# A decoder layer on one core: the steps at both ends of cross-attention rearranged

## Chip, core and metric

The kernel runs on one core of a Trainium2 chip. The metric is device time in microseconds (us) of one launch, the median of three runs. Engines are written as in the profile: PE (TensorE matmul, PEld its weight loads), DVE (VectorE), ACT (ScalarE), POOL (GpSimd) and SP (SyncE), which here only issues DMAs. A name with q (SPq, POOLq) is the engine's sequencer.

## The reference

One decoder layer on x of 2 x 512 rows by 512, with a context of 2 x 1024 rows: `x += self_attention(norm(x))`, `x += cross_attention(norm(x), ctx, mask)`, `x += ffn(norm(x))`. What matters here:

```
# cross-attention: query projection and output projection work on integers
def linear(x, w, b):                       # _w8a8_linear
    sx = max(max|x| per row / 127, 1e-8);  qx = clip(round(x / sx), -127, 127)
    sw = the same per output row of w;     qw likewise
    return (qx @ qw.T) * sx * sw + b
q = linear(x, wq, bq)                      # 16 heads of 32
attn = softmax(q @ k.T / sqrt(32) + mask)  # per head, 512 x 1024 per batch
x = x + linear(attn @ v, wo, bo)
# feed-forward: rows in 8 bits, weights in three values (-1, 0, 1)
y = norm(x); s = 127 / max|y| per row; qy = round(y * s) / s
h = silu(qy @ gate.T) * (qy @ up.T);  h = rms_norm(h) * ln_weight;  x = x + quantised(h) @ down.T
```

## The kernel before

Rows lie on the 128 partitions. The 1024 rows make eight tiles, four per batch (`TB = 4`). The program is a row of blocks; at a block's end every engine drains its queue and signals, and no engine starts the next block before all have. Inside a block each engine has its own list of instructions, in the order in which the code of that engine issues them, and semaphores are the only ties between them. Three blocks are touched.

**The query block** (`cross_queries_block`, from line 1036). It normalises x, makes integers of it (POOL, L1142), turns it (PE, L1101) and multiplies it with the query weights (PE, L1113). The result is eight tiles of 128 head channels x 512 rows, batch 0 first. For each of them DVE scales the product into `t1` (`scaled`, L1205), ACT adds the bias and rounds to the matmul's format, the high part (`high`, L1161), and DVE takes the rest, the low part (`low`, L1211). Both parts go to DRAM (SP, L1088), two stores of 256 KB per tile. High and low lie in a ring of four places, which borrows the memory of `xprobsT`; so `high` of tile i waits until the stores of tile i - 4 have landed (L1160). SP's list is: query weights, first keys (four DMAs, 2 MB), the two halves of the first mask (1 MB each), first values (0.5 MB), then the stores of tiles 0 and 1, a wait for the stores of tile 0, the load of the first queries (`load_queries`, four DMAs of 256 KB, L1018), and the other twelve stores. On ACT `high` of tiles 0 to 3 alternates with the evacuation of batch 1's turned rows; tiles 4 to 7 follow.

**Cross-attention** (`cross_attention_block`, from line 1250). It works in four groups of four units; a unit is four heads (a "quad", `qq`) and half of a batch's rows. A unit has eight items of 128 rows x 1024 context rows. A planner (`Plan`) gives each engine the same row of slots x: scores of an item on PE in slot x, mask and row maximum on DVE (L1552) one later, exponential on ACT (L1489) two later, transposes on PE (L1419) with their copies on ACT and DVE (L1500, L1563) from ten later, weighted values (L1435) eleven later, then the unit's output is turned back and scaled (L1577). Slots are only an order; nothing keeps time but the semaphores. SP loads the next quad's queries, keys and values (after all stores of the query block have landed, L1331), POOL turns the feed-forward's weights into three values in 24 pieces (L1351 to L1356) after it has seen both mask halves.

In the last group, from slot `PER` = 32 on, batch 0's output projection runs beside the last unit: integers of the output turned (PE, L1452, slots 32 and 33), evacuated (ACT, L1505), multiplied (PE, L1460, slots 34 and 35), scaled back (DVE, L1606, slots 35 to 38), added to x (POOL, L1385), and the statistics of the new rows taken (DVE, L1691, slots 36 to 39). Then come the variances (slot 40), 1/sqrt by POOL's power (L1705), one Newton step and the scales (DVE, slot 41), and the normalised rows: tiles 0 and 1 by ACT (L1510), 2 and 3 by POOL (L1389), slot 43. ACT loads the table for Silu in slot 38.

**The tail** (`tail_block`, from line 1744) holds the rest of the output projection and the whole feed-forward. It begins on ACT with rounding tiles 4 and 5 (`round_out`, L987), on DVE with batch 0's row maxima and scales (L2046, L1720 to L1725), on POOL with the rounding of batch 0's rows (L1998), which waits for these scales, and on SP with the loads of the three-valued weights, turned on the way (L1667). PE turns tiles 4 and 5 (L1824), multiplies them (L1832), turns batch 0's rows (L1842) and then starts the 32 steps of gate and up products (L1854, L1860).

Of the kernel before, what the change touches and what calls it, by code (L numbers as in the profile page):

```python
# [17 lines left out]
F32 = mybir.dt.float32  # L18
# [1017 lines left out]
def cross_queries_block(k, qd, w8, t0):  # L1036
# [5 lines left out]
    RING = 4  # L1042
    with ExitStack() as c:  # L1043
# [11 lines left out]
        t1 = k.sb("scaled_queries", [P, RING, 512], F32, c)  # L1055
        staging = t0.PT[:, :, :, :].rearrange("p a b c -> p (a b c)").bitcast(F32R)
        qst = [staging.rearrange("p (s i c) -> p s i c", s=2, i=RING)[:, part] for part in range(2)]
# [18 lines left out]
        def _(sp):  # L1076
# [5 lines left out]
            t0.load_mask(sp, 0, 1)  # L1082
            t0.load_values(sp, 0, 0)
            for i, (b, oc) in enumerate(queries):
                sp.wait_ge(s["lo"], i + 1)
                for part in range(2):
                    heads = qd[2 * b + oc // 2, part, 4 * (oc % 2):4 * (oc % 2) + 4]
                    sp.dma_start(heads.rearrange("h d t -> (h d) t"), f32(qst[part][:, i % RING, :]))\  # L1088
                        .then_inc(stored[i % RING], 16)
# [56 lines left out]
        def _(act):  # L1146
# [24 lines left out]
            for i in range(KC):  # L1171
                high(i)
                evacuate(TB + i)
            for i in range(KC, NQ):
                high(i)

        @block.vector
        def _(dve):
# [18 lines left out]
            def scaled(i):  # L1197
# [5 lines left out]
                if i >= RING:  # L1203
                    dve.wait_ge(s["lo"], i - RING + 1)
                nc.vector.scalar_tensor_tensor(t1[:, i % RING, :], b32[turn % 4][:, :], sw[:, oc:oc + 1],  # L1205
                                               sxb[:, b * T:b * T + T], ALU.mult, ALU.mult).then_inc(s["free32"], 1)

            def low(i):
                b, oc = queries[i]
                dve.wait_ge(s["hi"], i + 1)  # L1210
                nc.vector.scalar_tensor_tensor(qst[1][:, i % RING, :], t1[:, i % RING, :], bqx[:, oc:oc + 1],  # L1211
                                               f32(qst[0][:, i % RING, :]), ALU.add, ALU.subtract).then_inc(s["lo"], 1)
# [37 lines left out]
def cross_attention_block(k, O, w8, t0, tern, rw):  # L1250
# [21 lines left out]
    with ExitStack() as c:  # L1272
# [20 lines left out]
        NORMED = 9  # L1293
# [48 lines left out]
        def _(pool):  # L1342
# [895 lines left out]
```

## Time and profile before

| | |
|---|---|
| runs before | 1029.35, 1031.14, 1032.35 us; median 1031.14 |
| the profiled execution | 1029.93 us, of which the span of instructions is 1027.9 |
| query block | about 574.7 to 610.5 us of the span |
| cross-attention | 610.7 to 911.1 us |
| tail | 911.2 us to the end |
| busy | PE 89%, DVE 69%, ACT 57%, POOL 30% |

Times in the rows are us from the span's start, durations us or, where marked so, ns. A row of the timeline is start, length, engine, line, operation, output<-input, count, and in brackets how long the engine was idle before it and what it waited for. The granted clock (PEclk) is a share of full speed; 0.50 is the lower of TensorE's two levels.

### The profile page before, as it was taken

The page shows a single profiled execution, that of the slowest core. Times are in us where ns is not written, and L with a number is a line of the kernel's source. Part 1 is how long each engine was busy: PE and PEld are TensorE (multiplying, and loading weights), DVE is VectorE, ACT ScalarE, POOL GpSimd, SP SyncE. Part 2 cuts the span into 40 slices and gives each one's busy share as a digit, 9 for nine tenths or more (in the row PEclk, how much of TensorE's full clock was granted, in tenths as well). Part 3 has the DMA queues.
Part 4 walks back from the last instruction along what each step waited for, and adds up shares of the span by engine and source line. Part 5 has one row for each costly group of instructions (what it writes and reads, how often), then busy time and mean ns, then how long its engine had stood idle before and what let it go on. Part 6 is the DMA issues. An engine that isn't in the chain of part 4 may idle for free. (4 is left out here: it accounts for less than half of the span.)

```text
span 1027.9 us, 17035 instructions
## 1 busy us (share of the span) xinstructions
PE 917.6 (89%) x5600; PEld 675.4 (66%) x5614; DVE 710.3 (69%) x1606; ACT 585.5 (57%) x1187; POOL 313.1 (30%) x227
## 2 busy tenths in 40 slices
PE   6987876798999899989998539999999999968898
PEld 5865665686888788878877425666666666633444
DVE  3422663677776777767675658888888889656894
ACT  3337141455454444635452438887888888657774
POOL 0113000000000000000000208888988989336750
PEclk9999888999999999999999878999999999989999
DMA  5899642102100200101000599787598651058001
GB/s 177 277 386 331 192 113 82 42 1 62 32 1 1 71 20 0 37 24 31 0 11 1 143 309 233 196 192 181 180 263 183 167 163 53 1 117 171 1 11 72
DMA packets 94292, 116.36 MB, mean 113 GB/s; under 512 B 32672, under 2 KB 61984, under 8 KB 94112
## 3 DMA queue, kind: packets, MB, share of 16 engines
q1 hardware_dynamic: 85216, 83.72, 30.1%
q0 software_dynamic: 9024, 31.99, 9.7%
q8 instruction: 28, 0.46, 0.2%
q14 instruction: 24, 0.20, 0.1%
HBM read 83.18 MB, written 26.21 MB: 106 GB/s over the span
## 5 line engine op out<-in xcount | busy, mean ns | idle before, releaser
L1552 DVE CUSTOM_DVE_ANT_0 xprobs<-xscore,mask_half 128x1024 f32<-128x1024 f32 x128 | 155.3, 1215 | 3.6 <-PE xscore L1406 3.6
L1142 POOL TENSOR_SCALAR norm<-norm,row_inv_scale 128x512 f32<-128x512 f32 x8 | 5.4, 696 | 484.2 <-DVE row_inv_scale L1189 484.2
L1489 ACT ACTIVATE xprobs<-xprobs,xneg_max 128x1024 f32<-128x1024 f32 x128 | 146.2, 1143 | 3.0 <-DVE xneg_max L1552 3.0
L1419 PE MATMUL xtrans<-identity,xprobs 128*128 128x128 f32 x1024 | 135.2, 275 | 3.3 <-ACT xprobs L1489 1.1
L1419 PEld LDWEIGHTS xtrans<-identity,xprobs 128*128 128x128 f32 x1024 | 118.1, 141 | 25.2 <-ACT xprobs L1489 7.6
L808 ACT ACTIVATE probsT_hi<-trans_bank 128x128 fp32r<-128x128 f32 (+3 forms) x128 | 55.3, 432 | 134.0 <-PE trans_bank L726 74.8
L1563 DVE COPY xprobsT<-xtrans 128x512 f32<-128x512 f32 x128 | 88.4, 690 | 41.8 <-issue 23.1
L1406 PE MATMUL xscore<-packed_k,packed_q 128*128 128x512 f32 x256 | 97.9, 467 | 14.5 <-PEq L1043 13.3
L1500 ACT ACTIVATE xprobsT<-xtrans 128x512 f32<-128x512 f32 x128 | 76.5, 597 | 58.7 <-PE xtrans L1419 57.1
L798 ACT ACTIVATE probs<-probs,neg_max 128x512 f32<-128x512 f32 (+3 forms) x128 | 71.9, 562 | 44.4 <-DVE neg_max L895 41.6
L1352 POOL TENSOR_SCALAR ffn_weight_rows<-ffn_weight_rows 128x1024 f32<-128x1024 f32 x24 | 87.4, 3644 | 2.2
L1406 PEld LDWEIGHTS xscore<-packed_k,packed_q 128*128 128x128 f32 x256 | 40.5, 198 | 68.8 <-issue 59.9
L86 PE MATMUL proj_bank<-normT_hi,qk_weights_hi 128*128 128x512 f32 x160 | 67.0, 419 | 20.5 <-DVE qk_weights_lo L854 20.5
L1435 PE MATMUL xout_bank<-xprobsT,quad_v 128*32 128x256 f32 x1024 | 81.8, 391 | 1.0 <-DVE xprobsT L1563 1.0
L901 DVE RECIPROCAL inv_denominator<-denominator 128x1 f32<-128x1 f32 x128 | 20.4, 159 | 84.7 <-PE score_bank L88 73.2
L1355 POOL TENSOR_SCALAR ffn_weight_ternary<-ffn_weight_rows 128x1024 bf16<-128x1024 f32 x24 | 66.6, 2776 | 23.7 <-DMA ternary_wg<-ffn_weight_ternary 9.7
L914 DVE TENSOR_TENSOR probsT_lo<-trans_bank,probsT_hi 128x128 fp32r<-128x128 f32 (+3 forms) x128 | 62.2, 486 | 12.4 <-ACT probsT_hi L808 10.8
L87 PE MATMUL proj_bank<-normT_lo,qk_weights_hi 128*128 128x512 f32 x160 | 65.6, 410 | 0.0
L88 PE MATMUL proj_bank<-normT_hi,qk_weights_lo 128*128 128x512 f32 x160 | 65.6, 410 | 0.0
L895 DVE CUSTOM_DVE_ANT_0 probs<-score_bank,causal 128x512 f32<-128x512 f32 (+3 forms) x128 | 60.6, 473 | 3.4 <-PE score_bank L88 3.1
L726 PE MATMUL trans_bank<-identity,probs 128*128 128x128 f32 x320 | 55.9, 273 | 0.7 <-DVE probsT_lo L914 0.6
L86 PE MATMUL proj_bank<-o_weights_hi,attn_outT_hi 128*128 128x512 f32 x128 | 51.7, 404 | 4.8 <-DVE x L934 3.4
(245 smaller groups left out, 2159.0 us busy)
## 6 DMA issues: line engine op xcount, KB each, us to landing
packed_k<-keys_split SPq DMA_DIRECT2D x32, 512.0 KB, 12.9
packed_q<-queries_split SPq DMA_DIRECT2D x32, 256.0 KB, 6.1
keys_split<-key_hi SPq DMA_DIRECT2D x16, 256.0 KB, 4.6
keys_split<-key_lo SPq DMA_DIRECT2D x16, 256.0 KB, 5.2
ctx_rows<-in_wg POOLq DMA_DIRECT2D x8, 512.0 KB, 9.1
ctx_rows<-in_wu POOLq DMA_DIRECT2D x8, 512.0 KB, 7.9
values_scratch<-value_out SPq DMA_DIRECT2D x16, 256.0 KB, 2.3
ctx_rows<-in_wd POOLq DMA_DIRECT2D x8, 512.0 KB, 7.5
```

Source lines behind the costliest of these rows:

```text
L86: nc.tensor.matmul(out, stat_hi, mov_hi, start=start, stop=False)
L87: nc.tensor.matmul(out, stat_hi, mov_lo, start=False, stop=False)
L798: nc.scalar.activation(sl, sl, ACT.Exp, bias=nmax[:, h % 2, i:i + 1], scale=-1.0, accum_out=den[:, h % 2, i:i + 1]).then_inc(s["exp_done"], 1)
L1352: chain.link(nc.gpsimd.tensor_scalar(w, w, -ROUND, 1.0, ALU.add, ALU.min))
L1355: chain.link(nc.gpsimd.tensor_scalar(wtern[:, :], w, -1.0, None, ALU.max))
L1406: last = nc.tensor.matmul(p_s[i % 2][:, n * 512:n * 512 + 512], qp[qq][:, h, q0:q0 + P], kp[qq][:, h, n * 512:n * 512 + 512], start=True, ...
L1419: last = nc.tensor.transpose(p_t[hp][:, h2, t * P:t * P + P], S[u % 2][:, (2 * hp + h2) * HT + t, lb * P:lb * P + P], k.ident[:, :])
L1435: last = nc.tensor.matmul(p_o[u % 2][32 * h:32 * h + 32, 0, :], vp[qq][:, lb, 32 * h:32 * h + 32], PT[:, lb % 4, h, :], start=lb == 0, sto ...
L1489: nc.scalar.activation(sl, sl, ACT.Exp, bias=nmax[:, u % 2, i:i + 1], scale=-1.0, accum_out=den[:, u % 2, i:i + 1]).then_inc(s["exp"], 1)
L1500: nc.scalar.activation(PT[:, lb % 4, 0:2, :], p_t[0][:, :, :], ACT.Copy).then_inc(s["ev_a"], 1)
L1552: nc.vector.tensor_tensor_reduce(S[u % 2][:, i, :], p_s[i % 2][:, :], mask[UNITS[u][1]][:, i % HT, :], -1.0, BIG, ALU.add, ALU.min, nmax[: ...
L1563: nc.vector.tensor_copy(PT[:, lb % 4, 2:4, :], p_t[1][:, :, :]).then_inc(s["ev_v"], 1)
```

## The change

Two changes at once.

*Query block.* The staging has eight places, one per tile: four in `xprobsT` as before and four in a new buffer `late_queries`. ACT no longer waits for stores before `high`. SP issues the second mask half and the first values after all stores, and no longer loads the first queries; ACT does, after `high` and the evacuation of tile 3, behind a wait for the stores of tile 0. The ring of `t1` stays at four. In cross-attention DVE waits for all stores before the first item of the first group's second unit.

*End of cross-attention.* POOL's last step is the addition to x. The root is ACT's Sqrt (its table loaded in slot 36) and DVE's reciprocal, with the Newton step as before. ACT normalises all four tiles. The batch's row maxima and scales (DVE) and the rounding of tiles 4 and 5 (ACT) move from the tail's start into the end of this block; Silu's table is loaded at ACT's very end. The output products of tiles 0 to 3 and what follows have new slots.

```diff
             t0.load_keys(sp, 0, 0)
             t0.load_mask(sp, 0, 0)
-            t0.load_mask(sp, 0, 1)
-            t0.load_values(sp, 0, 0)
             for i, (b, oc) in enumerate(queries):
                 sp.wait_ge(s["lo"], i + 1)
...
-                if i == 1:
-                    sp.wait_ge(stored[0], 2 * 16)
-                    t0.load_queries(sp, 0, 0)
+            t0.load_mask(sp, 0, 1)
+            t0.load_values(sp, 0, 0)
...
                 act.wait_ge(s["free32"], turn_of["q", oc, b] + 1)
-                if i >= RING:
-                    act.wait_ge(stored[i % RING], i // RING * 2 * 16)
-                nc.scalar.activation(qst[0][:, i % RING, :], t1[:, i % RING, :], ACT.Identity,
+                nc.scalar.activation(qst(0, i), t1[:, i % 4, :], ACT.Identity,
...
             for i in range(KC):
                 high(i)
                 evacuate(TB + i)
+            act.wait_ge(stored[0], 2 * 16)
+            t0.load_queries(act, 0, 0)
             for i in range(KC, NQ):
                 high(i)
...
-        NORMED = 9
+        OUT_TR, OUT_MM = {0: (0, 1), 1: (2, 3)}, {1: (0, 1), 2: (2, 3)}
+        OUT_EV = {0: (0, 1), 1: (2, 3)}
+        DEQUANT, STATS = {2: (0, 1), 3: (2, 3)}, {3: (0,), 4: (1,), 5: (2, 3)}
+        ROOT_TABLE, VARIANCES, ROOT, NORMED = 4, 6, 6, 7
+        NORMALISE = {8: (0, 1), 9: (2, 3)}
+        ROW_MAX, ROW_SCALES = {9: (0, 1), 10: (2, 3)}, 11
+        PAIR_MAX, PAIR_ROUND = 8, 11
...
-            rw.root(pool, 0)
-            pool.wait_ge(l["rstd"], 1)
-            for t in range(2, TB):
-                nc.gpsimd.tensor_scalar(out_rows(O, t), k.X[:, t, :].rearrange("p (a b c) -> p a b c", a=2, b=2),
-                                        rw.rstd[:, t:t + 1], rw.nbias[:, t:t + 1], ALU.mult,
-                                        ALU.add).then_inc(l["y_pool"], 1)
...
+                    if x == PER + ROOT_TABLE:
+                        nc.scalar.activation(warm[:, :], k.round[:, :], ACT.Sqrt)
+                    if x == PER + ROOT:
+                        act.wait_ge(l["var"], 1)
+                        nc.scalar.activation(rw.tmp[:, 0:TB], rw.var[:, 0:TB], ACT.Sqrt).then_inc(l["root"], 1)
+                    for t in NORMALISE.get(x - PER, ()):
+                        normalise(t)
+                    if x == PER + PAIR_ROUND:
+                        round_out(TB)
+                        round_out(TB + 1)
             pipe.slots(act, slot)
+            act.wait_ge(l["root"], 1)
+            nc.scalar.activation(warm[:, :], k.round[:, :], ACT.Silu)
...
+                if isinstance(turn[0], int) and group(turn) == 0 and u == 1 and i == 0:
+                    for stored in t0.stored:
+                        dve.wait_ge(stored, t0.all_stored)
...
+                if x == PER + NORMED:
+                    dve.wait_ge(l["root"], 1)
+                    chain.link(nc.vector.reciprocal(rw.rstd[:, 0:TB], rw.tmp[:, 0:TB]))
+                    rw.norm_scales(dve, chain, 0)
+                if x == PER + PAIR_MAX:
                     dve.wait_ge(s["out"], ONE + GROUPS * NU - 1)
                     out_maximum(TB)
                     out_maximum(TB + 1)
...
+                for t in ROW_MAX.get(x - PER, ()):
+                    row_maximum(t)
+                if x == PER + ROW_SCALES:
+                    for part in range(3):
+                        rw.row_scales(dve, chain, 0, part)
```

The keys of the tables are slots after `PER`, the values tiles. In `tail_block` the lines that did these steps are gone: `round_out(TB)` and `round_out(TB + 1)` on ACT, the four `row_maximum(t)` and `rw.row_scales(dve, chain, 0, part)` on DVE.

## Rows read from the trace of the kernel before

**Rows 1.** The page, part 1: busy us and share of the span.
```profile
PE 917.6 (89%) x5600; PEld 675.4 (66%) x5614; DVE 710.3 (69%) x1606; ACT 585.5 (57%) x1187; POOL 313.1 (30%) x227
```
**Rows 2.** Windows: from:to, length, busy us per engine, PEclk, DMA share, GB/s.
```profile
575.70:590.50 14.80, 7.55 (x42) 5.88 (x44) 10.79 (x29) 10.72 (x17) 5.42 (x8) 0.77 1.00 234
...
600.40:605.40 5.00, 0.00 (x0) 0.00 (x0) 2.06 (x4) 0.54 (x1) 0.00 (x0) 0.64 1.06 259
605.40:611.50 6.10, 0.59 (x2) 0.53 (x3) 1.50 (x2) 2.22 (x3) 0.39 (x3) 0.50 1.05 405
...
907.00:911.00 4.00, 0.00 (x0) 0.00 (x0) 0.00 (x0) 0.00 (x0) 0.00 (x0) 0.75 0.00 0
```
**Rows 3.** Timeline of SP's DMA issues in the query block.
```profile
577.80 1.35 SPq L1033 DMA_DIRECT2D mask_half<-in_mask  x2
...
590.59 3.46 SPq L1088 DMA_DIRECT2D queries_split<-xprobsT  x4
598.90 1.74 SPq L1018 DMA_DIRECT2D packed_q<-queries_split  x4
600.69 9.63 SPq L1088 DMA_DIRECT2D queries_split<-xprobsT  x12
```
**Rows 4.** Timeline of ACT and DVE in the query block.
```profile
593.21 0.67 ACT L1153 ACTIVATE norm_intT<-xq_trans_bank,minus_round 128x512 bf16<-128x512 f32 x1
...
595.04 0.75 DVE L1205 SCALAR_TENSOR_TENSOR scaled_queries<-xq_bank,weight_scale,row_scale_bcast 128x512 f32<-128x512 f32 x1 [1.23 <-PE xq_bank L1113]
595.71 0.74 DVE L1211 SCALAR_TENSOR_TENSOR xprobsT<-scaled_queries,xq_bias,xprobsT 128x512 fp32r<-128x512 f32 x1
...
598.97 0.72 ACT L1161 ACTIVATE xprobsT<-scaled_queries,xq_bias 128x512 fp32r<-128x512 f32 x1 [5.09 <-DMA queries_split<-xprobsT]
...
608.72 0.75 DVE L1211 SCALAR_TENSOR_TENSOR xprobsT<-scaled_queries,xq_bias,xprobsT 128x512 fp32r<-128x512 f32 x1 [0.49 <-ACT xprobsT L1161]
```
**Rows 5.** Landing: values issued at 579.19, then second quad's last keys issued at 616.8.
```profile
DMA to landing us min/median/max: 18.4/18.4/18.4
...
DMA to landing us min/median/max: 18.3/18.3/18.3
```
**Rows 6.** Timeline: SP's second quad load, and PE's first item of that quad.
```profile
613.20 1.97 SPq L1018 DMA_DIRECT2D packed_q<-queries_split  x4
...
638.47 0.73 PE L1406 MATMUL xscore<-packed_k,packed_q 128*128 128x512 f32 x2
```
**Rows 7.** POOL's drain at the end of cross-attention (L1272) and the tail (L1762), ns.
```profile
L1272 POOLq DRAIN  x1: 5514/5514/5514, 905.4 to 905.4; - x1
...
L1762 POOLq DRAIN  x1: 1111/1111/1111, 995.6 to 995.6; - x1
```
**Rows 8.** Timeline of the end of cross-attention.
```profile
891.39 0.74 DVE L1606 SCALAR_TENSOR_TENSOR xattn_out<-xscore,xout_scale,oss_out_weight_and_scale 128x512 f32<-128x512 f32 x1
...
897.64 1.28 ACT L1533 ACT_TABLE_LOAD   x1
...
898.93 0.20 ACT L1533 ACTIVATE warm<-round 128x1 f32<-128x1 f32 x1
...
905.35 1.52 POOL L1389 TENSOR_SCALAR xattn_out<-x,rstd,neg_mean_rstd 128x512 f32<-128x512 f32 x2 [1.63 <-DVE neg_mean_rstd L1712]
...
905.49 1.51 ACT L1510 ACTIVATE xattn_out<-x,neg_mean_rstd,rstd 128x512 f32<-128x512 f32 x2
```
**Rows 9.** Timeline of the tail's start.
```profile
911.22 1.52 ACT L987 ACTIVATE xattn_out<-xattn_out,round,xout_inv_scale 128x512 f32<-128x512 f32 x2 [4.22 <-PEq L1272]
911.23 2.46 DVE L2046 TENSOR_REDUCE row_scale<-xattn_out 128x1 f32<-128x512 f32 x4 [4.68 <-PEq L1272]
912.09 1.97 PE L1824 MATMUL transpose_bank<-identity,xattn_out 128*128 128x128 f32 x8 [6.00 <-ACT xattn_out L987]
...
914.67 2.70 POOL L1998 TENSOR_SCALAR xattn_out<-xattn_out,row_scale 128x512 f32<-128x512 f32 x4 [7.80 <-DVEq L1726]
...
919.11 1.03 PE L1854 MATMUL gate_bank<-ffn_weightsT,norm_intT 128*128 128x512 bf16 x4
```
**Rows 10.** Issues 913:915 (page part 6's form): the weights' landing.
```profile
ffn_weightsT<-ternary_wu SPq DMA_TRANSPOSE x1, 5.3
```

More of the change, by code:

```diff
@@ L1054, in cross_queries_block, with qst @@
         minus_round = k.sb("minus_round2", [P, 1], F32, c)
-        t1 = k.sb("scaled_queries", [P, RING, 512], F32, c)
-        staging = t0.PT[:, :, :, :].rearrange("p a b c -> p (a b c)").bitcast(F32R)
-        qst = [staging.rearrange("p (s i c) -> p s i c", s=2, i=RING)[:, part] for part in range(2)]
+        t1 = k.sb("scaled_queries", [P, 4, 512], F32, c)
+        staging = [t0.PT[:, :, :, :].rearrange("p a b c -> p (a b c)").bitcast(F32R).rearrange("p (s i c) -> p s i c", s=2,
+                                                                                               i=4),
+                   k.sb("late_queries", [P, 2, 4, 512], F32R, c)]
+        def qst(part, i):
+            return staging[i // 4][:, part, i % 4, :]
         bt = [k.ps(f"xq_trans_bank{i}", [P, 512], F32, c) for i in range(4)]
@@ L1474, in slot @@
                 if isinstance(g, int) and g == GROUPS - 1:
-                    if PER <= x < PER + 2:
-                        transpose_out(2 * (x - PER))
-                        transpose_out(2 * (x - PER) + 1)
-                    elif PER + 2 <= x < PER + 4:
-                        project_out(2 * (x - PER) - 4)
-                        project_out(2 * (x - PER) - 3)
+                    for t in OUT_TR.get(x - PER, ()):
+                        transpose_out(t)
+                    for t in OUT_MM.get(x - PER, ()):
+                        project_out(t)
             pe.sem_inc(s["back"], ONE)
@@ L1506, in evacuate_out, with round_out @@
                                      ACT.Identity, bias=rw.minus_round[:, 0:1]).then_inc(l["ev"], 1)
+            def round_out(t):
+                act.wait_ge(l["o_inv"], 1)
+                rows = out_rows(O, t)
+                round_product(nc, rows, k.soinv[:, t:t + 1], rows, k).then_inc(l["o_int"], 1)
             def normalise(t):
@@ L1528, in slot @@
                 if isinstance(g, int) and g == GROUPS - 1:
-                    if PER <= x < PER + 2:
-                        evacuate_out(2 * (x - PER))
-                        evacuate_out(2 * (x - PER) + 1)
-                    if x == PER + NORMED - 3:
-                        nc.scalar.activation(warm[:, :], k.round[:, :], ACT.Silu)
-                    if x == PER + NORMED + 2:
-                        normalise(0)
-                        normalise(1)
+                    for t in OUT_EV.get(x - PER, ()):
+                        evacuate_out(t)
+                    if x == PER + ROOT_TABLE:
[8 more added lines that the diff above has]
+                        round_out(TB + 1)
             pipe.slots(act, slot)
+            act.wait_ge(l["root"], 1)
+            nc.scalar.activation(warm[:, :], k.round[:, :], ACT.Silu)
         @block.vector
@@ L1609, in dequantise_out, with row_maximum @@
                                                ALU.mult).then_inc(l["o_t1"], 1)
+            def row_maximum(t):
+                dve.wait_ge(l["y_there"], t + 1)
+                chain.step(nc.vector.tensor_reduce(rw.xs[:, t:t + 1], out_rows(O, t), AX.XYZ, ALU.max,
+                                                   apply_absolute_value=True))
             def batch0_rows(x):
@@ L1623, in batch0_rows @@
                     assert chain.n == TB + 2
-                if 0 <= x - PER - 3 < TB:
-                    dequantise_out(x - PER - 3)
-                if 0 <= x - PER - 4 < TB:
-                    rw.statistics(dve, chain, x - PER - 4)
-                if x == PER + NORMED - 1:
-                    rw.variances(chain, 0)
+                for t in DEQUANT.get(x - PER, ()):
+                    dequantise_out(t)
+                for t in STATS.get(x - PER, ()):
+                    rw.statistics(dve, chain, t)
+                if x == PER + VARIANCES:
+                    rw.variances(chain, 0)
+                if x == PER + NORMED:
[3 more added lines that the diff above has]
+                if x == PER + PAIR_MAX:
                     dve.wait_ge(s["out"], ONE + GROUPS * NU - 1)
```

39 lines of the change are left out of this document (12 added, 27 removed).

## The prediction

> **What bounds the kernel now.** I read the page first: PE is busy 89% of the span, so over the long stretches every engine waits for PE [rows 1]. The change touches two short stretches in which it doesn't: the block that makes cross-attention's queries (574 to 610 us) and the end of cross-attention (883 to 911 us). A time saved there moves everything behind it, as long as no transfer and no other engine comes late.
>
> In the query block the SP row shows the order: masks, values, the first four stores, a pause, the first queries' load, twelve more stores in 9.63 us [rows 3]. ACT and DVE show what stood still: ACT writes tile 4 only at 598.97, after 5.09 us idle for the first stores, though its `t1` was there at 595.79 (595.04 + 0.75), and DVE's last step ends at 609.47 [rows 4]. The cause is the ring of four staging places: tile i waits for the stores of tile i - 4, and these lie behind the loads. PE did nothing from 600.4 to 610.9: 0.59 us busy in the two windows that end at 611.5 [rows 2]. The stretch's end is SP's last issue (600.69 + 9.63 = 610.32), after which the next block starts; all others had waited for it.
>
> At the other end, the windows show 4.00 us, 907 to 911, with no engine at work [rows 2]. The block's own instructions say why: GpSimd's drain starts at 905.4 and takes 5.514 us, so to 910.95, while POOL's last instruction ended at 905.35 + 1.52 = 906.87 and ACT's at 907.00 [rows 7, 8]. So 4.1 us of drain are paid after all work is done. In the tail, where POOL's drain starts with its last instruction too, it takes 1.111 us [rows 7]. I don't know why this one is longer; what counts is that it begins to run out only after POOL's last instruction.
>
> **The query block.** Removed: ACT's waits for the ring, and SP's wait for the first stores with the four loads behind it. Moved: the second mask and the first values from ahead of the stores to behind them; the load of the first queries to ACT, behind its tile 3, before tile 4.
> *When are the first stores there?* Until 590.5 the queue moved 14.8 us x 234 GB/s = 3.46 MB [rows 2], which is the query weights (0.5 MB), the keys (2 MB) and the first mask (1 MB). Now the stores of tile 0 queue behind 1.5 MB more; afterwards they are next. SP issues them at 590.59 to 591.4 as before. Two stores are 0.5 MB, at 405 GB/s 1.3 us; with about 2 us for a landing I get 594.5 instead of 598.9. ACT ends its evacuation at 593.21 + 0.67 = 593.88, so it waits about 0.6 us. Bounds: 593.9 (no wait) and 598.9 (nothing gained).
> *ACT's four issues.* SP's take 1.74 us [rows 3]; no row shows ACT issuing a DMA. I take SP's price: 594.5 to 596.3. Tile 4 was possible from 595.8, so 0.5 us late. Behind ACT's wait are its four `high` steps, and DVE's `low` steps wait for those.
> *The last four tiles.* DVE needs 0.66 us start to start (595.04 to 595.71 [rows 4]) for a `scaled` or a `low`, so 1.33 us per tile: `low` of tile 4 ends at 597.8, 5 at 599.1, 6 at 600.5, 7 (which waits for ACT's 0.72) at 601.4, against 609.47.
> *SP.* Its last pair of stores is then issued 601.4 to 602.3, second mask and values (1.35 / 2 + 0.5) by 603.6. But the transfers are near their limit: with the queries' load among them the engines moved 259 GB/s, with stores alone 405 [rows 2]. From 594.5: 1 MB of load, about 4.4 us, and ten stores (2.56 MB), 6.3 us, so all has landed near 606, and SP's issues are held back when much is outstanding (before, twelve took 9.63 us, waits included). I take 604.3 for the end; bounds 603.4 and 607.8 (below). So the block ends 6.0 us earlier; bounds 2.5 and 6.9.
> *What is late next?* The first queries: 1 MB issued by 596.3, sharing with 1 MB of stores at 259 GB/s, there at about 602.5: before 604.3. The second mask is needed eight score tiles on (616), the values at 621; both should land by 611. The second quad's keys and queries were issued from 613.20, the last keys landed 18.3 us after an issue at 616.8, at 635.1, and PE reaches them at 638.47 [rows 5, 6]. SP now issues them after the last store has landed, 606 to 607, behind 1.5 MB: about 3 us of the 6.5 us lead are lost, landing near 632, need near 632.5. Tight, but it fits. DVE's added wait for the stores stands before that eighth tile, ten us after they landed: nothing. The granted clock was 0.64 and then 0.50, the lower of its two levels, in PE's pause [rows 2]; I let it fall again and come back as long after the start as now: no change.
>
> Beside this stands a rule of the Trainium skill. "DMA: Bandwidth & Descriptors", section "Issuing engines are not separate DMA queues", says that DMAs of any issuing engine share the same 16 engines and interleave, and that a second issuer saves issue time only. The rows bear on it so far that 4 MB of stores and 1 MB of loads stay what they were; if the second queue gave only SP's issue time, that is rival B.
>
> **The end of cross-attention.** Added inside: on PE the first product one slot earlier (the sum of its work is the same); on ACT a Sqrt table and a root of 4 columns in place of POOL's power, all four normalisations instead of two (each 0.76), the two roundings (1.52) that the next block begins with, and the Silu table at the very end; on DVE a reciprocal and, from the next block, four row maxima (2.46) and the scale steps (about 0.9, from 913.69 to POOL's start) [rows 8, 9].
> I set the slots out with these durations. PE is full to about 897 either way. The dequantisations start 1.4 us earlier (890.0 for 891.39), the additions on POOL end at 896.5, variances at 899.7, root 900, scales 901.5; tile maxima of the next pair to 903.9; ACT normalises 901.8 to 905.4; DVE's row maxima 904.5 to 906.9, scales to 907.8, last unit scaled to 908.2. ACT: last unit out 905.4, roundings to 907.3, Silu table 1.28 + 0.20 to 908.8. POOL's drain runs from 896.5 and is hidden even at 5.5 us. So the block ends at 908.9 and the next starts 2.1 us earlier (909.05 for 911.2).
> In the next block PE started at 912.09, behind the first rounding; now at once, so 2.9 us earlier in the same time axis, and POOL rounds its rows at 909.1 in place of 914.67. PE's first product was at 919.11, right behind its transposes. Its weights had landed 5.3 us after an issue at about 913.3 (the second of SP, 2.1 us behind the first at 911.2), at 918.6 [rows 9, 10]; SP can issue them only 2.1 us earlier, landing 916.5. Product then at 916.6: 2.5 us gained, 2.1 from the block's end and 0.4 of slack. Bounds: 0 (DVE's longer list ends as late as the drain did) and 4.1 (all of the drain).
>
> A second rule, on ScalarE. Its table load took 1.28 us, ran without an idle note before it and was followed at once by an ACTIVATE at 898.93 [rows 8]. "ScalarE: Activation LUTs" of the Trainium skill, section "What ACT_TABLE_LOAD costs", gives about 1.38 us of drain on top, 2.66 in all. With it ACT would end at 910.2 and the tail would gain 1.1 instead of 2.5; this trace speaks against it, and I go by the trace.
>
> **Sum.** 6.0 + 2.5 = 8.5 us. The profiled execution took 1029.93 us (span 1027.9 and 2.0 around it), so 1021.4. The median of the runs before lies 1.2 us higher, so I forecast 1022.5 us.
>
> **Rivals.**
> A, the forecast: both stretches pay, 1020 to 1025. Chance 0.66.
> B, the stores of tile 0 come as late as before (598.9), because the bytes and not the order decide. ACT then issues to 600.7, tile 4 at 600.7, DVE ends at 605.5, SP at 607.8: 2.5 us gained, 1026.1. For it: 405 GB/s of stores looks like a limit. Against: mask and values really were ahead of them. Chance 0.14.
> C, the end doesn't pay: DVE got 3.4 us of work before its last step, and if the maxima wait for ACT the block ends at 911 again. 6.0 us gained, 1025.1. Against: the earlier dequantisations give 1.4 us back. Chance 0.08.
> B and C together give 1028.6, no change: 0.08 (with smaller mishaps).
> D, slower. The mask, the values and then the second quad's loads come one behind the other. Behind a full queue the values took 18.4 us [rows 5]; issued at 603.6 they land at 622, and if the second quad's loads, which took 21.9 us from first issue to last landing, get their turn only then, they land at 644 against a need at 632.5. PE stands 11.5 us, 3.0 more than all that is gained: 1034.1. It decides from a landing past 641. Against: those 18.4 us were behind 3.5 MB, and here 1 to 1.5 MB are outstanding. Chance 0.04.
>
> About 0.3%, 3.1 us, is what a measurement here can tell from no change. Faster by more (under 1028.0): A, B, C and a little of the pair, 0.88. Within: 0.08. Slower: 0.04. Range 1018.5 to 1028: the upper bounds together give 1029.9 + 1.2 - 11.0 = 1020.1, less some noise and a clock that stays up in PE's shorter pause before the feed-forward; the upper end takes in B and C each alone.
>
> **What would show it.** In the query block: ACT's first `packed_q` issue near 594.5, no ring wait, DVE's last step near 601.4, PE's first score near 604.5. At the second quad: no wait of PE for `packed_k` (D if there is). At the end: POOL's last work is an addition near 896.5 + shift, its drain ends early, the last drain is ACT's or DVE's, and the gap with no engine at work shrinks from 4.0 us to under 1. In the feed-forward: PE's first product right at the landing of the first weights, 7.5 us after the block's start. Wrong if ACT's issues take several us each, if SP's stores are held back past 606, or if PE waits anywhere in cross-attention's loop where it didn't.

## The result, and the profile after

The changed kernel takes 1021.27 us (1020.47 to 1023.74, five runs) against 1031.14 (1029.35 to 1032.35). The ratio is 0.9916, 95% interval 0.9895 to 0.9937: faster, by 0.8%. The profiled execution took 1021.23 us, of which the span is 1019.2.

Comparing five moments of the two traces gives a ledger of the 8.7 us by which the span shrank (us from each span's start):

| stretch | before | after | gained |
|---|---|---|---|
| start to query block (unchanged code) | 574.75 | 573.69 | 1.1 |
| query block to PE's first score | 36.16 | 30.95 | 5.2 |
| first score to PE's first turning of batch 0's output (slot 32) | 271.78 | 272.00 | -0.2 |
| from there to the tail's start | 28.49 | 25.93 | 2.6 |
| tail | 116.63 | 116.55 | 0.1 |

The first line has nothing to do with the change. The start of the query block varied from 573.7 to 577.6 in the twelve profiles of this kernel's versions, so in what follows I compare, beside the whole time, "the stretch" from the query block's start to PE's first score, and "the end" from slot 32 to the tail's start.

First the page's part 1. Busy times are almost those of [rows 1]: the work is the same, the idle time is less.
```profile
PE 918.9 (90%) x5600; PEld 678.1 (67%) x5614; DVE 710.0 (70%) x1607; ACT 587.8 (58%) x1192; POOL 310.2 (30%) x224
```
The timeline of SP's queue around the query block, against [rows 3, 6] (start, length, queue, line, operation, count):
```profile
589.50 6.68 SPq L1091 DMA_DIRECT2D queries_split<-xprobsT  x8
597.10 5.49 SPq L1091 DMA_DIRECT2D queries_split<-late_queries  x8
602.63 0.65 SPq L1033 DMA_DIRECT2D mask_half<-in_mask  x1
603.33 0.72 SPq L1029 DMA_DIRECT2D quad_v<-values_scratch  x1
...
607.23 3.28 SPq L1018 DMA_DIRECT2D packed_q<-queries_split  x4
610.55 1.85 SPq L1024 DMA_DIRECT2D packed_k<-keys_split  x4
```
The timeline of ACT and then DVE in the same stretch, against [rows 4]:
```profile
592.12 0.67 ACT L1154 ACTIVATE norm_intT<-xq_trans_bank,minus_round 128x512 bf16<-128x512 f32 x1
593.36 2.16 ACTq L1018 DMA_DIRECT2D packed_q<-queries_split  x4
595.57 1.33 ACT L1160 ACTIVATE late_queries<-scaled_queries,xq_bias 128x512 fp32r<-128x512 f32 x2 [2.78 <-DVE scaled_queries L1206]
...
599.09 0.72 ACT L1160 ACTIVATE late_queries<-scaled_queries,xq_bias 128x512 fp32r<-128x512 f32 x1 [0.60 <-DVE scaled_queries L1206]
...
593.95 0.75 DVE L1206 SCALAR_TENSOR_TENSOR scaled_queries<-xq_bank,weight_scale,row_scale_bcast 128x512 f32<-128x512 f32 x1 [1.23 <-PE xq_bank L1114]
...
598.97 1.62 DVE L1212 SCALAR_TENSOR_TENSOR late_queries<-scaled_queries,xq_bias,late_queries 128x512 fp32r<-128x512 f32 x2
```
The idle note of 5.09 us for stores is gone. The bracket of 2.78 names DVE, but that idle time is the wait for the first stores (landed at 593.3) and the four issues of 2.16 us. DVE ends at 600.59 (598.97 + 1.62) and SP at 604.05. Between the two nothing computes, so the block's end is still SP's. SP was behind by then: from tile 5 on it issued without a pause (598.42 to 602.59), and tile 7's two stores, ready at 600.59, went out only from 601.26 (timeline of SP):
```profile
601.26 1.33 SPq L1091 DMA_DIRECT2D queries_split<-late_queries  x2
```

The end of cross-attention and the tail's start, timeline of all engines, against [rows 8, 9]:
```profile
887.54 2.50 POOL L1393 TENSOR_TENSOR x<-x,xattn_out 128x512 f32<-128x512 f32 x2 [0.61 <-DVE xattn_out L1620]
...
887.88 1.28 ACT L1537 ACT_TABLE_LOAD   x1
...
893.39 0.20 ACT L1540 ACTIVATE newton<-variance 128x4 f32<-128x4 f32 x1 [1.58 <-DVE variance L1726]
...
897.32 1.51 ACT L1515 ACTIVATE xattn_out<-x,neg_mean_rstd,rstd 128x512 f32<-128x512 f32 x2
...
898.10 2.46 DVE L1627 TENSOR_REDUCE row_scale<-xattn_out 128x1 f32<-128x512 f32 x4
...
899.31 1.51 ACT L987 ACTIVATE xattn_out<-xattn_out,round,xout_inv_scale 128x512 f32<-128x512 f32 x2
...
900.83 1.28 ACT L1548 ACT_TABLE_LOAD   x1
...
901.58 0.42 DVE L1591 TENSOR_TENSOR xattn_out<-xout_bank,xinv_den 128x256 f32<-128x256 f32 x1 [0.21 <-DVE row_scale L1752]
...
902.13 0.20 ACT L1548 ACTIVATE warm<-round 128x1 f32<-128x1 f32 x1
...
902.57 2.22 SPq L1694 DMA_TRANSPOSE ffn_weightsT<-ternary_wg  x1
...
902.64 2.69 POOL L2023 TENSOR_SCALAR xattn_out<-xattn_out,row_scale 128x512 f32<-128x512 f32 x4 [12.59 <-POOLq L1273]
...
902.78 1.94 PE L1851 MATMUL transpose_bank<-identity,xattn_out 128*128 128x128 f32 x8 [2.88 <-PEq L1273]
...
905.04 3.02 PE L1859 MATMUL out_bank<-oss_out_weight_and_scale,ffn_hidden 128*128 128x512 bf16 x7 [0.33 <-issue]
...
910.41 1.03 PE L1881 MATMUL gate_bank<-ffn_weightsT,norm_intT 128*128 128x512 bf16 x4
```
The drains at the block's end, against [rows 7] (ns min/median/max, then the start):
```profile
L1273 POOLq DRAIN  x1: 5816/5816/5816, 888.3 to 888.3; - x1
L1273 ACTq DRAIN  x1: 3312/3312/3312, 899.0 to 899.0; - x1
```
A drain is issued ahead of its engine's work, so its length alone says little: what counts is its end against the end of the last work. GpSimd's last addition ends at 890.04 and its drain at 888.32 + 5.82 = 894.14, again 4.1 us later, but now 8 us before anything needs it. The last drain is ACT's (899.04 + 3.31 = 902.35), hard behind its table load and warm-up. Before, the corresponding end was GpSimd's.

Windows of both places, against [rows 2] (from:to, length, busy of PE, PEld, DVE, ACT and POOL, PEclk, DMA share, GB/s):
```profile
600.00:602.00 2.00, 0.00 (x0) 0.00 (x0) 0.60 (x1) 0.00 (x0) 0.00 (x0) 0.64 1.06 404
602.00:604.50 2.50, 0.00 (x0) 0.00 (x0) 0.00 (x0) 0.05 (x1) 0.05 (x2) 0.50 1.05 406
...
614.00:619.00 5.00, 4.76 (x15) 2.69 (x14) 3.23 (x6) 3.63 (x8) 4.92 (x2) 0.50 1.09 213
619.00:624.00 5.00, 5.00 (x38) 3.53 (x36) 4.04 (x8) 3.70 (x8) 4.58 (x5) 0.80 1.04 212
...
899.90:902.50 2.60, 0.00 (x1) 0.00 (x0) 1.79 (x7) 2.40 (x4) 0.00 (x0) 0.70 0.00 0
902.50:907.00 4.50, 3.90 (x13) 2.45 (x15) 2.04 (x5) 1.37 (x2) 2.69 (x4) 0.50 0.74 145
```
The 4 us with no engine at work are gone: in the 2.6 us before the block's end ACT and DVE work. The clock was down to 0.50 after both of PE's pauses, as before.

Behind the query block the transfers are at their limit and move only 213 GB/s from 614 on. That isn't new; a window of the kernel before:
```profile
622.00:626.00 4.00, 3.95 (x14) 2.78 (x14) 1.51 (x4) 2.80 (x6) 3.66 (x4) 0.54 1.07 211
```
What is new is that PE needs their results earlier. The timeline of PE has its first item of the second quad, against [rows 6], at:
```profile
632.53 0.73 PE L1408 MATMUL xscore<-packed_k,packed_q 128*128 128x512 f32 x2
```
It bears no wait, but that quad's last keys landed at 631.7. The lead of 3.4 us before (635.1 against 638.47) is 0.8.

### The profile page after: what moved, and what is told of

Same layout as the page of the kernel before. It is cut to its first block and busy times, and to the rows that moved or that the text cites. A ratio compares the mean times of both kernels' runs of the same rounds, so it can differ in the third digit from the quotient of the medians.

```text
span 1019.2 us, 17037 instructions
## 1 busy us (share of the span) xinstructions
PE 918.9 (90%) x5600; PEld 678.1 (67%) x5614; DVE 710.0 (70%) x1607; ACT 587.8 (58%) x1192; POOL 310.2 (30%) x224
## 5 line engine op out<-in xcount | busy, mean ns | idle before, releaser
L1363 POOL TENSOR_SCALAR ffn_weight_ternary<-ffn_weight_rows 128x1024 bf16<-128x1024 f32 x24 | 66.6, 2774 | 24.6 <-DMA ternary_wg<-ffn_weight_ternary 10.3
```

What stands on the lines that cost most here:

```text
L1363: chain.link(nc.gpsimd.tensor_scalar(wtern[:, :], w, -1.0, None, ALU.max))
```

## The experiments

Each kernel has a short name: q_only and t_only (one part alone), early_loads (second mask and values ahead of the stores again), sp_queries (SP issues the first queries' load), ring_wait (waits of the ring of four put back), late_loads and keys_first (two later orders of the loads), weights_later (GpSimd's loads later), change_again (the changed kernel unaltered), pool_late (a late GpSimd instruction) and drains (a small kernel by itself).

### The parts by themselves

One kernel with the query block's part alone, one with the end of cross-attention alone.

`query part alone:  before.py with the diff of cross_queries_block and the added DVE wait`

> The change to the query block alone (with DVE's wait for the stores), the end of cross-attention as before. If the two parts are independent and the gain lies where the spans of before and after differ, the stretch from the query block's start to PE's first score is 5.2 us shorter and the whole 5 to 6 us: about 1025.5. A rival is that the early start is given back later at the second quad's loads (PE waiting at its ninth unit item pair): then the gap between PE's first score and the output transposes of the last group grows by over 1 us and the gain is under 4.

`end alone:  before.py with the diff of cross_attention_block's last group and of the tail`

> The change to the end of cross-attention alone. My forecast's second term: 2.5 us, 2.1 of it at the block's end, so about 1028.6. GpSimd's drain must end before the other engines' work. If the two parts help one another, this and the query part alone sum to clearly less than the 8.7 us of both.

Measured: query part 1025.64 us, ratio 0.9959 (0.9944 to 0.9973); end 1027.08 us, ratio 0.9969 (0.9955 to 0.9983). By stretches the query part takes 29.75 us to the first score and leaves the end at 28.5; the end alone leaves 36.05 there and takes 25.93, the very number of the whole change. The parts add up within the noise: 4.1 and 3.1 in thousandths make 7.2, against 8.4 measured for both (6.3 to 10.5) and 7.5 in the repetition below. That the query block gained 6.4 us here and 5.2 in the whole change tells how far one profile of this stretch may be off: about 1 us. The query part alone also had a short wait of PE that the whole change had not, by the list of waits (us in total, times, longest):
```profile
PE xscore L1407 <- DMA packed_k<-keys_split: 1.6, 1, 1.6
```
This is the place of rival D, with a seventh of its price.

### Order or bytes (rival B)

```diff
             t0.load_mask(sp, 0, 0)
+            t0.load_mask(sp, 0, 1)
+            t0.load_values(sp, 0, 0)
             for i, (b, oc) in enumerate(queries):
...
-            t0.load_mask(sp, 0, 1)
-            t0.load_values(sp, 0, 0)
```

> The changed kernel, but second mask and first values go out ahead of the stores again. The step of my forecast under test: the first stores landed early (593.3) because 1.5 MB less lay ahead of them. If so, they land near 598 again, ACT issues the first queries from there, DVE's last low part comes at about 604.7 instead of 600.6, and the block ends about 2 us later than in the changed kernel (1023.3). The rival, that bytes and not their order set the end: SP's last issue stays within 0.5 us of 604.0, since the same 6.5 MB are to be moved, and the time doesn't change.

Measured: 1023.34 us, ratio 0.9936 (0.9921 to 0.9951). The timeline of ACT's queue, then SP's:
```profile
599.57 1.79 ACTq L1018 DMA_DIRECT2D packed_q<-queries_split  x4
...
602.95 4.55 SPq L1093 DMA_DIRECT2D queries_split<-late_queries  x8
```
The block began at 574.84, so the queries' load was issued 24.7 us into it, against 19.7 in the changed kernel and 24.15 before (598.90 - 574.75). With 1.5 MB ahead of them the first stores are as late as before. In the eight other profiles in which ACT issues this load it goes out 19.5 to 20.8 us into the block, so the order decides, and B falls. The stretch takes 33.25 us, 2.3 more than in the changed kernel: that is what the order is worth there. The loop got 0.8 us of it back (271.20 us against 272.00), and the ratios alone don't separate the two kernels, since their intervals overlap.

### Who issues the first queries' load

```diff
                     sp.dma_start(...).then_inc(stored[i % 4], 16)
+                if i == 1:
+                    sp.wait_ge(stored[0], 2 * 16)
+                    t0.load_queries(sp, 0, 0)
...
-            act.wait_ge(stored[0], 2 * 16)
-            t0.load_queries(act, 0, 0)
```

> The changed kernel, but SP issues the first queries' load again, after the stores of tile 1 and behind its own wait for the stores of tile 0 (eight staging places and the late mask and values kept). If ACT's queue saves only issue time, the first stores land as in the changed kernel (near 593.4), SP's list gets 1.7 to 2.2 us longer, but with its stores held back by the transfers anyway the block ends under 1 us later: 1021.3 to 1022.3. A rival is that SP's wait holds back the stores of tiles 2 and 3 (due at 592.1): then DMA idles for a while and the block ends 2 us later or more.

Measured: 1021.64 us, ratio 0.9925 (0.9901 to 0.995); stretch 31.33 us, 0.4 more than the changed kernel, which one profile can't tell from nothing. SP issued the load at 593.57 in 1.76 us, right when the first stores were there, and ACT's tile 4 then followed undelayed at 595.17. The move to ACT's queue is the part of the change that brings little. What it saves SP in issuing, it costs ACT in 2.16 us between its tiles.

### The ring of four

```diff
                 act.wait_ge(s["free32"], turn_of["q", oc, b] + 1)
+                if i >= 4:
+                    act.wait_ge(stored[i % 4], 2 * 16)
```

> The changed kernel with ACT's waits of the ring of four put back (before the high part of tile i it waits for the stores of tile i - 4; memory as in the changed kernel). The stores of tiles 0 to 3 landed at 593.3, 594.6, 595.9 and 602.1 there. Theory: the first three cost nothing any more because the stores land early; only tile 7 waits, from 599.1 to 602.1, so DVE's last part comes near 603.7, SP's last pair of stores at 603.7 to 604.6, mask and values to 606: 2 us late, 1023.3. Rival: the ring was the whole cause, then most of the 5 to 6 us of the query block come back (1026).

Measured: 1025.95 us, ratio 0.9955 (0.994 to 0.9969); stretch 32.86 us, 1.9 more. Timeline of ACT:
```profile
604.59 0.72 ACT L1162 ACTIVATE late_queries<-scaled_queries,xq_bias 128x512 fp32r<-128x512 f32 x1 [4.02 <-DMA queries_split<-xprobsT]
```
Tiles 4 to 6 found their stores landed, only the last tile waited, 4.02 us, for the stores of tile 3. DVE's last step came 30.4 us after the block's start instead of 26.9, so 3.5 later; but the block's end only 1.9 later. In the changed kernel SP was behind and ended 3.45 us after DVE. Here it had paused for 3.3 us, its last two stores took 0.80 us instead of 1.33, and it ended 1.9 us after DVE; its timeline:
```profile
606.12 0.80 SPq L1091 DMA_DIRECT2D queries_split<-late_queries  x2
```
The whole time is 1026, where the rival had it, and not the 1023.3 of the theory. But of what this profile has over the changed kernel's, 2.0 us lie ahead of the block and 1.2 behind its first score, and only 1.9 in the stretch: the stretch bears out the theory, the whole time is not explained. Order (2.3), eight places (1.9) and issuer (0.4) make 4.6 of the 5.2 us; they overlap, and each is the difference of two single profiles, so the sum is a guide and no proof.

### Second mask and values later still, and the second quad's keys first

```diff
-            t0.load_mask(sp, 0, 1)                  # end of the query block
-            t0.load_values(sp, 0, 0)
...
+            t0.load_mask(sp, 0, 1)                  # start of cross-attention
+            t0.load_values(sp, 0, 0)
+            t0.load_keys(sp, 0, 1)                  # only in the second kernel
```

> The changed kernel with second mask and first values issued by SP at the start of cross-attention instead of at the end of the query block. The block then ends with SP's last store, 1.4 us earlier (PE's first score at 603.2 for 604.6). If the second quad's keys stay on time, 1.4 us faster than the changed kernel: 1019.9. But they landed only 0.8 us before PE wanted them there, and 1.6 us after in the run of the query part alone: as the keys' transfer depends on the bytes before it, not on the block's start, most of the 1.4 us should turn into PE's wait for packed_k; then the time is that of the changed kernel within 0.7 us.

> As late_loads, and SP issues the second quad's keys (2 MB, which wait for no store) right behind the values, before it waits for the stores. The engines then have work from 604 on instead of a gap, and the keys should land 3 us earlier, near 628: PE never waits for packed_k, and the 1.4 us stay: 1019.9, and less spread between runs than the changed kernel. Rival: the keys ahead of them delay the second quad's queries (1 MB) to past 631 and PE waits for these.

Measured: 1023.28 us, ratio 0.9937 (0.9915 to 0.9959), without the keys; 1026.14 us, ratio 0.9961 (0.994 to 0.9981), with them, where 1019.9 was expected. The first shortened the stretch to 29.08 us, 1.9 less than the changed kernel, yet its profiled span is 1019.6 against 1019.2. Its block began 0.8 later, its attention loop lost 0.9, its tail 0.7. In the loop PE waited for the second quad's keys:
```profile
PE xscore L1408 <- DMA packed_k<-keys_split: 0.6, 1, 0.6
```
With the keys issued ahead of the second queries it was these that came late:
```profile
PE xscore L1408 <- DMA packed_q<-queries_split: 3.0, 1, 3.0
```
The time between the landing of the last store and that of the second quad's last load is 23.3 us in late_loads, 26.0 in keys_first and 24.6 in the changed kernel (607.1 to 631.7), but 26.9 in the changed kernel's repetition below; differences of this size are scatter. Neither order took PE's wait away: the other order only picked which of the two loads PE waits for.

### GpSimd's weight loads out of the way, beside the changed kernel again

```diff
         @block.gpsimd
-            load(0)                                 # 512 KB each, ahead of the waits for the two mask halves
-            load(1)
...                                                  # the two waits
+            load(0)
+            load(1)
```

It also has the later mask and values of late_loads.

> The changed kernel with the second mask and first values issued at the start of cross-attention (as in late_loads), and with GpSimd's first two loads of feed-forward rows (512 KB each) issued after its two mask steps instead of ahead of them. Theory one, the second quad's keys are kept waiting by other transfers in flight: 1 MB less competes ahead of them, the query block keeps the 1.9 us that late_loads won (29.1 us instead of 31.0), TensorE's wait of 0.6 us for the second quad's keys goes, and GpSimd's later chain is hidden by its slack; the time is 1 to 1.5 us under the changed kernel's of the same call. Rival, the same bytes land in the same time whatever their order, or GpSimd's chain of row loads becomes late for the feed-forward part: the difference to the changed kernel is under 0.5 us, or a wait on GpSimd shows in the feed-forward part.

> The changed kernel once more, unaltered, so that the other run of this call has it beside it. Expected: its ratio to the kernel before as measured first, 0.990 to 0.994, and its stages within 0.3 us of the first profile's: query block 31.0 us, end of cross-attention 25.9 us. If the medians of single runs scatter by more than the effects in question, its time will be off by up to 2 us with the stages unchanged, the difference lying ahead of the query block.

Measured side by side: 1022.70 us (1021.90 to 1026.23), ratio 0.9926 (0.9905 to 0.9947), for the first; 1023.59 us (1020.73 to 1026.65), ratio 0.9925 (0.9904 to 0.9946), for the unaltered changed kernel. The medians differ by 0.9 us, which these runs can't tell from nothing (both spread over 4 us or more). By stages the theory behind the first falls: the stretch took 30.34 us and not 29.1, and the wait that was to go is still there. Timeline of POOL, and the list of PE's waits:
```profile
612.90 1.51 POOL L1354 DMA_DIRECT2D ffn_weight_rows<-in_wg  x2 [8.25 <-DMA mask_half<-in_mask]
```
```profile
PE xscore L1408 <- DMA packed_k<-keys_split: 0.6, 1, 0.6
```
GpSimd issued its megabyte 8 us later, and the keys landed 23.4 us after the last store, as in late_loads, with the same wait of 0.6.

The repetition shows the two changed stages as firm and the rest as loose: query block 31.04 us (30.95), end 25.93 (25.93), while the profiled span was 1024.9. Of the 5.7 us more, 2.9 lie ahead of the query block, 2.2 in the loop and 0.5 in the tail. In the loop a wait shows that the first profile had not, at PE's first item of the second quad:
```profile
636.96 0.73 PE L1408 MATMUL xscore<-packed_k,packed_q 128*128 128x512 f32 x2 [1.46 <-DVE xneg_max L1566]
```
The bracket names DVE, but the step that PE needs from it had ended by 634.8; what came last were the keys, landed at 636.84, 0.12 us before PE began, as much as in five of the variants whose lists name the keys (q_only, pool_late, ring_wait, late_loads, weights_later). So the cover that I forecast at 0.5 us is at times a wait of 1.5 us, in the changed kernel itself. Both series of the changed kernel together have a median of 1023.2 us (eleven runs).

### A late GpSimd instruction, and what its drain costs

The changed kernel with one tiny GpSimd instruction that waits for the last scaled output:

```diff
                 nc.gpsimd.tensor_tensor(...)        # POOL's additions, its last work so far
+            pool.wait_ge(s["out"], ONE + GROUPS * NU)
+            nc.gpsimd.memset(spot[:, :], 0.0)       # 128 x 1
```

> The changed kernel with one more POOL instruction at the very end of cross-attention: a memset of 128x1 (0.1 us) that waits for DVE's last scaling. If GpSimd's drain costs 4.1 us after its last instruction whatever that was, the next block starts at about 906.4 instead of 902.6, 3.9 us later, and the time is about 1025. If the long drain came of heavy two-input work or the power just before it, the memset's drain is under 0.5 us and the time changes by less than that.

Measured: 1027.71 us, ratio 0.9969 (0.9953 to 0.9984). Timeline, then the drain at the block's end:
```profile
906.59 0.10 POOL L1397 MEMSET spot<- 128x1 f32 x1 [12.08 <-DVE xattn_out L1594]
```
```profile
L1273 POOLq DRAIN  x1: 4179/4179/4179, 906.6 to 906.6; - x1
```
The end takes 29.89 us instead of 25.93. The memset lies beside ACT's last step and is over at 906.69; the drain ends at 910.77, 4.08 us later, and the tail waits for it. So what it costs follows from GpSimd working last, not from what it does there. The whole time is 2.7 us above the expected 1025: PE also waited 3.4 us for the second quad's keys in this execution, one more instance of the thin cover.

What the drain's length depends on was measured by itself, in a kernel of 139 us that leaves the whole layer out and only copies x through. Its blocks give GpSimd a few DMAs and additions, each awaited:

```
block    GpSimd's list
L36      4 additions
L44      1 DMA, 16 additions
L54      8 DMAs, 16 additions
L65      1 DMA, 16 additions, memset
L76      4 additions
L84      16 additions, behind a DMA that SP issued
```

> A kernel of its own that leaves all of the layer out and only copies x: six blocks in which GpSimd works alone, to read the length of its drain after its last instruction. In order: four additions of 128x512; one DMA issued by GpSimd, waited for, then sixteen additions (20 us); eight such DMAs and sixteen additions; one DMA, sixteen additions and a memset of 128x1; four additions again; a DMA issued by SP, waited for, then sixteen additions. In the layer the drain ran 4.1 us past the last instruction in cross-attention, where GpSimd issues 49 DMAs, and not measurably in the query block and the tail, where it issues none. Theory: a block in which GpSimd issued a DMA, however long ago, pays about 4 us (blocks two, three and four), the others under 0.1 us. Rival: it depends on the number of DMAs (block three longer than two), or not on DMAs at all.

Measured, the drains of these blocks:
```profile
L36 POOLq DRAIN  x1: 34/34/34, 15.1 to 15.1; - x1
...
L44 POOLq DRAIN  x1: 124/124/124, 37.0 to 37.0; - x1
...
L54 POOLq DRAIN  x1: 701/701/701, 80.9 to 80.9; - x1
...
L65 POOLq DRAIN  x1: 268/268/268, 103.3 to 103.3; - x1
...
L76 POOLq DRAIN  x1: 53/53/53, 108.4 to 108.4; - x1
...
L84 POOLq DRAIN  x1: 34/34/34, 129.4 to 129.4; - x1
```
The theory of a fixed 4 us in any block with a DMA falls: one DMA makes 124 - 34 = 90 ns, eight make 667 ns, 83 each, though all had landed and 16 additions lay between. A DMA by SP makes nothing. (The 268 ns of L65 begin while its memset still runs; 0.15 us of them lie behind it.) In cross-attention GpSimd issues 49 DMAs (24 loads of weight rows, 24 stores and one more), and 4.08 us / 49 = 83 ns. So the price per DMA fits the layer too; no run took DMAs away from GpSimd in the layer itself. The 1.111 us in the tail [rows 7], where GpSimd issues none, are its last addition running out.

## Why the prediction was right

The query block began 1.06 us earlier than before, so the forecast moments of this block are lowered by that before they are compared.

**First stores and their load: right.** Forecast 594.5, so 593.4; measured 593.36. The sum by bytes ahead of the stores held, and early_loads shows that the bytes were the cause.

**ACT's four issues: near.** 1.8 us taken from SP's row, 2.16 measured (1.8 to 2.3 in the others).

**DVE's last step: right.** Forecast 601.4, so 600.3; measured 600.6.

**SP's end: the term that was mis-sized.** Forecast 604.3, so 603.2; measured 604.05. I had SP start its last two stores with DVE's last step and need 0.9 us for them. But SP was still 0.7 us behind with tile 6, and the two took 1.33 us: from DVE's end at 600.59 to the last store's issue at 602.59 it took 2.0 us. Mask and values then took 0.65 and 0.72. From DVE's end to SP's end it was 3.45 us against 2.9 in the forecast, its 0.7 for held-back issues included, and DVE itself was 0.3 late. So the block gave 5.2 us instead of 6.0. The repetition gave 5.1, the query part alone 6.4: the forecast lies within what single profiles scatter.

**What was to be late next.** First queries forecast at 602.5 (601.4 with the shift), landed at 600.9. Second mask at 610.6, in time; values forecast by 611, landed only at 616.1, still without a wait of PE. For the second quad I forecast 0.5 us of cover; it was 0.8 here, but the repetition had a wait of 1.5 us instead, and in seven of the variants PE waited 0.2 to 3.4 us. I had named a wait in the loop as a sign of being wrong, and it came: this part of the forecast held in one of two profiles of the changed kernel, which is luck. Rival D's mechanism exists, but not its price: with the late mask and values the second quad's loads land 23 to 27 us after the last store (22 before) and not 38. They didn't queue behind the values: these landed at 616.1 and the second quad's first queries at 616.4.

**The clock** fell to 0.50 as forecast, but came back somewhat later after PE's start than I let it. By the windows' means (0.87 in 620:624 here, 0.54 in 622:626 before) it rose at about 621.0, 16.4 us after the first score, against 625.7 and 14.8. First score to PE's second quad took 27.9 us against 27.6 before.

**The end of cross-attention: right, with one item wrong inside.** PE began to turn batch 0's output 6.05 us earlier than before (876.64 against 882.69), so here the forecasts are lowered by that. Additions on POOL forecast to end at 890.5, measured 890.04; root at 894.0, measured to begin at 893.39; ACT's normalisation 899.4 and 898.8; roundings 901.3 and 900.8; Silu's table and warm-up 902.8 and 902.3; block's end 902.9 and 902.57. So 2.56 us were gained against 2.1. The 0.4 us that I had counted as slack in the tail weren't there: PE's first product came 7.84 us after the block's start (7.93 before, 7.5 forecast), though its weights had landed at 909.8. It came behind PE's own row, as it had before, and not right at the weights' landing. PE began 0.7 us earlier in the block (0.21 us after its start against 0.91), but its output products, at a clock of 0.50, took 3.02 us. In the kernel before:
```profile
914.38 2.38 PE L1832 MATMUL out_bank<-oss_out_weight_and_scale,ffn_hidden 128*128 128x512 bf16 x7 [0.33 <-issue]
```
There the mean clock from 915 to 918 was already 0.87. That took back 0.64 us of the 0.7. The two misses cancel, which is luck: 2.5 forecast, 2.65 measured.

**The two rules weighed.** The table load of 1.28 us at 900.83 was followed by its ACTIVATE at 902.13, and ACT's drain ended at 902.35. The 1.38 us of drain that the Trainium skill's "ScalarE: Activation LUTs", section "What ACT_TABLE_LOAD costs", puts on top did not appear here either; with them the block would have ended near 903.7. The row on the issuer (0.4 us from ACT's queue, in sp_queries) agrees with the Trainium skill's "DMA: Bandwidth & Descriptors", section "Issuing engines are not separate DMA queues", that a second issuer saves issue time only. I had tied that case to rival B, and that was wrong: the second queue brought next to nothing, and yet the first stores came early. The gain came from what stood ahead of what.

**The sum.** 6.0 + 2.5 = 8.5 forecast, 5.2 + 2.65 - 0.2 = 7.7 measured in the stretches, and 1.1 us from unchanged code brought the profiled span to 8.7. The profiled execution came out at 1021.23 us for a forecast of 1021.4 only because this 1.1 us, which the change didn't make, stood in for the 0.8 missing in the stretches: luck. The forecast of 1022.5 us for the median lies between the two series (1021.27 and 1023.59).

## What to carry to other kernels

When buffers wait for stores, look at what stands ahead of the stores in the queue before adding buffers: here moving 1.5 MB of loads that are needed later was worth about as much in the stretch (2.3 us) as four more places (1.9). End a block with an engine whose drain is short: GpSimd's grew with every DMA that it had issued in the block (83 ns each), so give its last work to another engine or let it finish some microseconds early. Once a pause is cut, look for the next load by its distance to its use: here it shrank from 3.4 us to 0.8 in one profile and to a wait of 1.5 in another, and none of three further orders of the same loads made the kernel measurably faster.

## What was not expected of the hardware

GpSimd's drain at a block's end took 83 to 90 ns for each DMA that GpSimd had issued in the block, long landed or not (34 or 53 ns for none, 124 for one, 701 for eight; 4.08 us behind the last work for 49). One case is different: in the changed kernel's first block, with 26 DMAs of GpSimd, the drain took 8.5 us, from 99.3 to 107.8. There the last transfer landed only at 106.7, 1.1 us before the drain's end, so most of its length lay ahead of that landing. How much of the rest is the price per DMA was not separated.

The transfers' rate depended on what was moved at an equal share of busy time: 404 to 406 GB/s with stores, mask and values under way (600 to 604.5), 213 GB/s with mostly the second quad's packed queries and keys (614 to 619). By the code each packed load (L1018, L1024) writes 32 of the 128 partitions, the mask and the values write all 128, and the stores read all 128. That the rate comes from this was not tested. Issuing, too, was slower with much outstanding: two 256 KB stores took SP 1.33 us at 601.26, 0.80 after SP's pause in ring_wait, and two of the 256 KB loads at 598.9 in the kernel before 0.87 (1.74 for four).
